# Graph attention on one core: the maxima of all edges by scans over rows of 128 edges, instead of pair by pair inside the loop

## The chip, the cores and the metric

The kernel runs on one core of one Trainium2 chip. The metric is the device time of one execution in microseconds, and the median of several runs is quoted. The core has five engines with queues of their own: TensorE (PE, with its weight loads as PEld), VectorE (DVE), ScalarE (ACT), GpSimd (POOL) and SyncE (SP), which only issues transfers here.

## The reference, cut to what matters

Four graph layers follow one another on 6250 nodes of 128 features, each with a residual and a normalization. There are 200000 edges, sorted by their target `dst`. The change concerns the first layer, an attention over the incoming edges of each node:

```python
z = h @ W.T
e = leaky_relu((z @ w1)[src] + (z @ w2)[dst], 0.01)
m = segment_max(e, dst)
num = exp(e - m[dst])
alpha = num / segment_sum(num, dst)[dst]
h_agg = segment_sum((rel_emb[etype] * alpha)[:, None] * z[src], dst)
```

The later layers are a mean over neighbours, three weighted convolutions, and a layer whose messages are filtered by edge attributes.

## The kernel before, in words

Edges are padded to 196 groups (NG) of 1024 (GE), each of 8 tiles (TILES) of 128 edges. Nodes are 49 blocks (NB) of 128. A *pair* is a group together with one block that its targets touch; registers hold the first and the last block of each group, loaded from `table_dst`. Four groups make a turn (SLOTS), 49 turns the whole (TURNS).

The kernel is a row of stages, each a block in which every engine has its own program, and which ends for all engines together:

1. A prelude and the products z. The scores of source and target are two more columns of z.
2. The building of two dense adjacency matrices: DVE writes one-hots into `ring` (lines 829, 832, 843), PE multiplies them (913), ACT moves the windows (961, 977). Beside this POOL gathers the rows z[src] of every group from DRAM (520), having copied eight indices per partition (516), and stores them as `z_edges` (505). After the last tile one window is mended, and SP stores it (780).
3. The attention (lines 1030 to 1350), which the change rewrites.
4. The dense products of layers two and three, from 5051 us on.
5. The last layer, over edges sorted by source (lines 1748 to 1868). Its sums (373, 379, 386) have the same form as those of the attention.

Inside the attention, the loop over groups does everything for a group's pairs. For the maxima, ACT makes `away`, a large number where an edge's target is another node (1094), and `mask_t`, the one-hot of targets with nodes in partitions (1099); PE spreads the source scores over all partitions (1169, 1175); DVE subtracts and takes the maximum over 1024 edges (1300). Small DVE operations fold that into a running maximum per node, split in three bf16 parts `q` (1305 to 1325). PE then *looks*: eight products of `mask_t` with `q` bring target score and maximum back to the edges (1189). DVE forms e - m (1333 to 1342), ACT takes the exponential (1149) and that of the step of the running maximum (1150). POOL multiplies by the relation weight (1046), ACT scales the group's rows in eight operations (1106). At last come the sums: DVE makes two half one-hots of 128x512 (379), PE multiplies them with the rows in fp32 (1206), and DVE adds the result to the node's sum, rescaled by the step of its maximum (1269, 1271). PE takes the looks of a group before the sums of the group before it, and DVE likewise. POOL issues the loads of `rows` (1034), SP those of `dst_bc` (427), the group's targets broadcast to all partitions.

## Time and profile before

| what | value |
|---|---|
| median of three runs | 9425.4 us (9416.35 to 9429.57) |
| span of the profiled execution | 9422.5 us |
| PE, DVE, ACT, POOL busy | 7624.8, 4037.7, 3255.1, 5567.4 us |
| mean granted clock of PE | 0.888 |
| attention stage | 3207.9 to 5050.2 us of the span |

The span runs from the first to the last instruction of the profiled execution; the trace gives no other time for that execution. The busy times are sums over stages with different limits, so a stage's own busy times and waits are to be read for what it is worth.

### The profile page before, as it was taken

How to read it: one execution, taken by the hardware profiler on the slowest of the kernel's cores; microseconds unless marked ns; L12 is line 12 of the kernel's file. 1: busy time of each engine (PE TensorE's matmuls, PEld its weight loads, DVE VectorE, ACT ScalarE, POOL GpSimd, SP SyncE). 2: the span in 40 equal slices, each digit the busy share in tenths (PEclk: the TensorE clock that was granted, in tenths of full speed). 3: DMA queues.
4: the chain of work that ended last, by engine and by line, in shares of the span. 5: the costliest groups of instructions: out<-in, count | busy, mean ns of one | idle time of the engine just before them, and what ended most of it. 6: DMA issues, size and time to landing. Idle time of an engine off the chain costs nothing. (4 is left out here: it accounts for less than half of the span.)

```text
span 9422.5 us, 155371 instructions
## 1 busy us (share of the span) xinstructions
PE 7624.8 (81%) x38400; PEld 4762.1 (51%) x38401; DVE 4037.7 (43%) x9289; ACT 3255.1 (35%) x5403; POOL 5567.4 (59%) x5492
## 2 busy tenths in 40 slices
PE   1998888888888576666667999999999888888886
PEld 1554444444444366555554444444444655566664
DVE  5887777774444366666654110000011332332333
ACT  4012334565555476666552000000000332332332
POOL 4888788877777010000003666676766677777775
PEclk6999999999999766666667999999999999999998
DMA  4233445566666443333325999999998322322222
GB/s 121 75 105 123 150 162 177 201 231 219 212 223 224 160 145 129 118 112 106 99 93 197 332 322 345 337 334 337 330 339 289 94 78 76 78 78 78 78 77 67
DMA packets 563155, 1661.17 MB, mean 176 GB/s; under 512 B 115314, under 2 KB 312030, under 8 KB 519495
## 3 DMA queue, kind: packets, MB, share of 16 engines
q1 hardware_dynamic: 352666, 1182.75, 35.8%
q0 software_dynamic: 206976, 473.99, 16.9%
q8 instruction: 104, 1.70, 0.1%
q10 hardware_dynamic: 3312, 1.94, 0.1%
q14 instruction: 97, 0.79, 0.0%
HBM read 1174.46 MB, written 483.82 MB: 176 GB/s over the span
## 5 line engine op out<-in xcount | busy, mean ns | idle before, releaser
L913 PE MATMUL wide<-ring 128*128 128x392 bf16 x14112 | 2501.0, 339 | 496.2 <-DVE ring L843 259.5
L520 POOL DMA_INDIRECT z_got<-z_table,z_idx x1568 | 2113.4, 1348 | 597.6 <-issue 430.2
L913 PEld LDWEIGHTS wide<-ring 128*128 128x128 bf16 x14112 | 1408.5, 100 | 1588.5 <-issue 820.9
L1672 POOL DMA_INDIRECT sorted_recs<-dn_rec_in,type_f x1568 | 1512.1, 964 | 735.2 <-issue 444.9
L1763 POOL DMA_INDIRECT l_rows<-h_table,l_recs x1568 | 1558.6, 994 | 520.1 <-issue 477.5
L1487 PE MATMUL wide<-stream,X 128*128 128x512 f32 (+1 forms) x2548 | 1048.1, 571 | 23.5 <-DVE X L1613 17.8
L1046 POOL TENSOR_TENSOR row_scale<-rows,rel 128x8 f32<-128x8 f32 x196 | 38.9, 198 | 1451.2 <-ACT m_scale L1150 1451.2
L1206 PE MATMUL wide<-rows,onehot 128*128 128x130 f32 x3904 | 845.0, 403 | 42.7 <-issue 21.1
L373 PE MATMUL wide<-l_rows,l_onehot 128*128 128x128 f32 x3904 | 579.3, 310 | 366.6 <-DVE X L386 366.6
L1206 PEld LDWEIGHTS wide<-rows,onehot 128*128 128x128 f32 x3904 | 788.0, 308 | 91.8 <-issue 91.5
L1862 DVE TENSOR_TENSOR l_rows<-l_filters,l_rows 128x1024 f32<-128x1024 f32 x196 | 240.3, 1226 | 1327.9 <-DMA l_rows<-h_table,l_recs 1310.5
L1487 PEld LDWEIGHTS wide<-stream,X 128*128 128x128 f32 x2548 | 468.3, 191 | 569.4 <-issue 549.8
L373 PEld LDWEIGHTS wide<-l_rows,l_onehot 128*128 128x128 f32 x3904 | 530.9, 218 | 409.9 <-DVE X L386 409.9
L832 DVE TENSOR_TENSOR ring<-ring,parts 128x1536 bf16<-128x1536 bf16 (+1 forms) x394 | 692.5, 1758 | 65.9 <-issue 65.9
L1658 DVE TENSOR_TENSOR A<-A,wide 128x512 f32<-128x512 f32 (+1 forms) x13 | 8.5, 657 | 1564.4 <-PE wide L1450 1564.4
L829 DVE TENSOR_TENSOR ring<-iota_h,src_r 128x512 bf16<-128x512 f16 (+1 forms) x394 | 271.6, 689 | 948.4 <-PE wide L913 883.2
L961 ACT COPY wide<-zero_f 128x784 f32<-128x784 f32 x788 | 642.1, 815 | 66.8 <-PEq L567 17.0
L977 ACT COPY A<-wide 128x784 f32<-128x784 f32 x392 | 318.1, 812 | 938.9 <-PE wide L913 916.0
L843 DVE TENSOR_SCALAR ring<-iota_h,slot_at 128x784 bf16<-128x784 f16 (+1 forms) x1568 | 596.2, 442 | 0.0
L977 ACT COPY H<-wide 128x784 f32<-128x784 f32 x392 | 318.1, 812 | 723.0 <-PE wide L913 715.5
L1487 PE MATMUL wide<-stream,H 128*128 128x512 f32 (+1 forms) x1274 | 522.5, 570 | 4.8 <-DMA stream<-w_dense 4.8
L1828 ACT COPY l_attr_t<-wide 64x1024 f32<-64x1024 f32 x196 | 197.2, 1006 | 950.5 <-PE wide L1781 950.5
(262 smaller groups left out, 8640.2 us busy)
## 6 DMA issues: line engine op xcount, KB each, us to landing
stream<-w_dense SPq DMA_DIRECT2D x252, 1792.0 KB, 9.5
stream<-c_dense SPq DMA_DIRECT2D x84, 1792.0 KB, 9.2
z_edges<-z_got POOLq DMA_DIRECT2D x196, 528.0 KB
rows<-z_edges POOLq DMA_DIRECT2D x196, 528.0 KB
dst_bc<-in_dst_row SPq DMA_DIRECT2D x196, 512.0 KB, 3.6
c_dense<-A SPq DMA_DIRECT2D x49, 1568.0 KB
w_dense<-A SPq DMA_DIRECT2D x49, 1568.0 KB
c_dense<-H SPq DMA_DIRECT2D x49, 1568.0 KB
```

The costliest lines, as they stand in the source:

```text
L373: ins = e.matmul(sums_bank[:, 0:width], lhsT=onehot[:, t, :], rhs=group_rows[:, t, 0:width], start=(t == 0), stop=(t == TILES - 1))
L520: e.indirect_dma_start(out=z_got[:, s, t, :], out_offset=None, in_=z_table, in_offset=bass.IndirectOffsetOnAxis(ap=z_idx[:, s, t:t + 1], a ...
L829: e.tensor_tensor(to[:, :, 0, :], iota_h[:, 0:P].unsqueeze(1).to_broadcast([P, n, P]), src_r[:, bass.ds(t, n)].unsqueeze(2).to_broadcast([ ...
L832: e.tensor_tensor(to[:, :, 1:4, :], to[:, :, 0:1, :].to_broadcast([P, n, 3, P]), parts[:, bass.ds(t, n), :].unsqueeze(3).to_broadcast([P, ...
L843: e.tensor_scalar(ring[:, at:at + spans * WC], iota_h[:, 0:spans * WC], slot_at[:, bass.ds(t + k, 1)], None, ALU.is_equal).then_inc(s_made, 1)
L913: ins = e.matmul(banks[:, bass.ds(to[v], 1), int(m > 0), 0:WC].rearrange("p a x -> p (a x)"), lhsT=slots[:, k, m * P:(m + 1) * P], rhs=slo ...
L961: e.copy(pairs[k].rearrange("p (a x) -> p a x", a=2)[:, :, 0:WC], zero_f[:, 0:1].unsqueeze(2).to_broadcast([P, 2, WC])).then_inc(s_gone, 1)
L977: e.copy(staging[k][:, :, :, WN * n:WN * (n + 1)], window(n % 4))
L1206: ins = e.matmul(to, lhsT=onehot[:, t, :], rhs=rows[:, s, t, 0:SW_], start=(t == 0), stop=(t == TILES - 1))
L1487: ins = e.matmul(agg_bank[first % 2][:, 0:w], lhsT=stationary[p][:, b, :], rhs=stream[:, l % STREAMS, 0:w // HB, k, :], start=(b == 0), st ...
L1672: e.indirect_dma_start(out=sorted_recs, out_offset=bass.IndirectOffsetOnAxis(ap=pos_i[:, g * TILES + t:g * TILES + t + 1], axis=0), in_=re ...
L1763: e.indirect_dma_start(out=rows[:, k, t, :], out_offset=None, in_=h_table, in_offset=bass.IndirectOffsetOnAxis(ap=recs[:, k, t, R_DST:R_DS ...
```

## The change

All maxima are found ahead of the sums, once for the whole graph, and the loop over pairs is split into two loops with a chain of wide operations between them.

- *Layout.* A tile is now 128 consecutive edges, where it had been every eighth edge of a group. Rows of `z_edges` have 130 columns, no longer 132, as the bf16 parts of the score are gone.
- *Building.* POOL keeps the eight source scores of each group in `s_all` with one more copy per group. The register arithmetic for the windows is changed (a mask instead of an addition on PE; one more operation per window on ACT), and the windows start two further on.
- *First loop.* DVE makes the target mask with one comparison per pair, from 16-bit targets into two alternating buffers; PE makes eight products of three columns per pair with the parts of the target score; ACT copies the result once per two groups. SP loads `dst_bc` at half the bytes into four slots.
- *Chain.* The scores are turned so that each partition holds rows of 128 consecutive edges, forward and reversed (13 blocks each way). Scans take the running maximum inside a row, a scan over the row ends carries it from row to row through DRAM, and a second scan finishes it. The two directions are turned back and their maximum is the maximum of the edge's target. Groups from the first unsorted one on would take a slower path; for sorted targets this is the last group alone. Then one exponential for all edges, and `rel` is multiplied by it.
- *Second loop.* SP loads the rows, POOL scales a group's 128x1024 values in one product, ACT puts the exponentials into one column, DVE makes the half one-hots and adds each pair's sums with one plain addition, PE does the sums. Nothing is rescaled.

The core of the diff (lines that go are shown in the building alone; those of the old loops stand in the kernel above):

```diff
                 e.sem_inc(note["pool"], 1)
+                e.tensor_copy(s_all[:, bass.ds(g * TILES, TILES)], z_got[:, s, :, S_SRC]).then_inc(s_kept_s, 1)
                 e.dma_start(z_edges[bass.ds(g, 1), :, :, :].rearrange("a p t w -> (a p) t w"), z_got[:, s, :, :]
                             ).then_inc(s_zput[s], 16)
...
+                        e.wait_ge(s_kept_s, i * 2 + s)
...
-                    e.reg_add(gone, bases[k], spans)
+                    e.reg_alu(gone, bases[k], WINDOW_BITS, op=ALU.bitwise_and)
+                    if spans > 2:
+                        e.reg_add(gone, gone, spans - 2)
                     e.wait_ge(s_gone, gone)
...
+        def load_turn(e, i, regs):
+            e.load([r for pair in regs for r in pair], table_dst[0:1, bass.ds(i * (2 * SLOTS), 2 * SLOTS)])
...
             @block.gpsimd
             def _(e):
+                e.wait_ge(s_w_, 1)
                 with e.Fori(0, TURNS) as i:
                     for s in range(SLOTS):
+                        e.wait_ge(s_rows[s], (i + 1) * 16)
                         e.sem_inc(note["pool"], 1)
+                        e.tensor_tensor(rows[:, s, :, 0:F], rows[:, s, :, 0:F],
+                                        rel[:, bass.ds(i * (SLOTS * TILES) + s * TILES, TILES)].unsqueeze(2
+                                        ).to_broadcast([P, TILES, F]), ALU.mult).then_inc(s_scaled, 1)
...
+                with e.Fori(0, TURNS) as i:
+                    for s in range(SLOTS):
+                        e.wait_ge(s_free[s], i + 1)
+                        e.sem_inc(note["sp"], 1)
+                        e.dma_start(rows[:, s, :, :],
+                                    z_edges[bass.ds(i * SLOTS + s, 1), :, :, :].rearrange("a p t w -> (a p) t w")
+                                    ).then_inc(s_rows[s], 16)
...
+                with e.Fori(0, TURNS) as i:
+                    for s in range(SLOTS):
+                        e.wait_ge(s_rows[s], (i + 1) * 16)
+                        e.sem_inc(note["act"], 1)
+                        e.copy(rows[:, s, :, F], s_all[:, bass.ds(i * (SLOTS * TILES) + s * TILES, TILES)]
+                               ).then_inc(s_col, 1)
 
...
+                with e.Fori(0, TURNS) as i:
+                    load_turn(e, i, regs)
+                    for s in range(SLOTS):
+                        h = s // 2
...
+                        lo, hi = same_range(e, regs[s])
+                        with e.Fori(lo, hi) as b:
+                            e.reg_add(c, c, 1)
+                            e.reg_alu(mask_side, c, 1, op=ALU.bitwise_and)
+                            e.wait_ge(s_ot, c)
+                            e.sem_inc(note["pe"], 1)
+                            at = e.snap(mask_side, min_val=0, max_val=1) * GE
+                            for t in range(TILES):
+                                to = (s % 2) * LOOK + 3 * t
+                                ins = e.matmul(bank[h][:, to:to + 3], lhsT=mask_t[:, bass.ds(at + t * P, P)],
+                                               rhs=flat(s_dst_p[:, bass.ds(b, 1), 0:3]), start=False, stop=False,
+                                               skip_group_check=True)
+                            ins.then_inc(s_look, 1)
+                        if s % 2:
+                            e.matmul(bank[6][0:1, 0:1], lhsT=one_col[:, 0:1], rhs=one_col[:, 0:1], start=True,
...
+                with e.Fori(0, TURNS) as i:
+                    load_turn(e, i, regs)
+                    for s in range(SLOTS):
+                        lo, hi = same_range(e, regs[s])
+                        e.wait_ge(s_scaled, i * SLOTS + (s + 1))
+                        e.wait_ge(s_col, i * SLOTS + (s + 1))
+                        e.sem_inc(note["pe"], 1)
+                        with e.Fori(lo, hi):
+                            e.reg_add(c2, c2, 1)
+                            e.reg_alu(side, c2, 1, op=ALU.bitwise_and)
+                            to = flat(pair_sums[:, bass.ds(e.snap(side, min_val=0, max_val=1), 1), 0:SW_])
+                            for h in range(2):
+                                e.wait_ge(half_ready[h], c2)
+                                e.sem_inc(note["pe"], 1)
+                                for t in range(4 * h, 4 * h + 4):
+                                    ins = e.matmul(to, lhsT=onehot[:, t, :], rhs=rows[:, s, t, 0:SW_],
+                                                   start=(t == 0), stop=(t == TILES - 1))
+                                ins.then_inc(half_done[h], 1)
+                        e.matmul(bank[6][0:1, 511:512], lhsT=one_col[:, 0:1], rhs=one_col[:, 0:1], start=True, stop=True
+                                 ).then_inc(s_free[s], 1)
+
...
+                with e.Fori(0, TURNS) as i:
+                    load_turn(e, i, regs)
+                    for s in range(SLOTS):
+                        lo, hi = same_range(e, regs[s])
+                        e.wait_ge(s_bc[s], (i + 1) * 16)
+                        e.sem_inc(note["dve"], 1)
+                        with e.Fori(lo, hi) as b:
+                            e.reg_add(c, c, 1)
+                            e.reg_alu(side, c, 1, op=ALU.bitwise_and)
+                            e.wait_ge(s_look, c)
+                            e.sem_inc(note["dve"], 1)
+                            e.tensor_scalar(mask_t[:, bass.ds(e.snap(side, min_val=0, max_val=1) * GE, GE)],
+                                            dst_bc[:, s, :], node_id[:, bass.ds(b, 1)], None, ALU.is_equal
+                                            ).then_inc(s_ot, 1)
+                        e.drain().then_inc(s_bcf[s], 1)
+
...
+                e.wait_ge(s_kept3, 1)
+                e.tensor_reduce(target_scores, targets_3.rearrange("p (n k) -> p n k", k=3), AX, ALU.add)
+                e.drain()
+                e.tensor_tensor(s_all[:, :], s_all[:, :], target_scores, ALU.add)
+                e.tensor_tensor(apart_next[:, 1:LINE], tile_dsts[:, 1, 1:LINE], tile_dsts[:, 0, 0:LINE - 1],
+                                ALU.is_equal)
+                e.memset(apart_next[:, 0:1], 0.0)
...
+                e.memset(half_way[:, 0:P], 0.0)
+                e.drain().then_inc(s_e, 1)
+                apart(apart_next)
...
+                def scan():
+                    e.tensor_tensor_scan(peaks, breaks[:, :], lines, -BIG, ALU.add, ALU.max)
+                    e.drain()
+
+                e.wait_ge(s_lines_in, 1)
+                scan()
+                e.tensor_copy(ends[:, :], peaks.rearrange("p (n x) -> p n x", x=P)[:, :, P - 1])
+                e.drain().then_inc(s_tile, 1)
+                e.wait_ge(s_ends_in, 32)
...
+                e.drain()
+                e.tensor_tensor(brought[:, 1:LINE], top_tile[:, 0:LINE - 1], apart_next[:, 1:LINE], ALU.add)
+                e.memset(brought[:, 0:1], -BIG)
+                e.drain().then_inc(s_topped, 1)
+
...
+                e.wait_ge(s_carried, 1)
+                firsts = lines.rearrange("p (n x) -> p n x", x=P)[:, :, 0]
+                e.tensor_tensor(firsts, firsts, bank[6][:, 0:2 * BLOCKS], ALU.max)
+                e.drain()
+                scan()
+                e.drain().then_inc(s_peaks, 1)
...
+                e.wait_ge(s_back2, 1)
+                e.tensor_tensor(top_of, strays_top, first_bank[:, 0:NT], ALU.max)
+                e.drain()
+                e.tensor_tensor(top_of, top_of, last_bank[:, 0:NT], ALU.max)
+                e.drain()
+                e.tensor_tensor(s_all[:, :], s_all[:, :], top_of, ALU.subtract)
+                e.drain().then_inc(s_under, 1)
                 e.memset(A[:, 0:NB * SW_], 0.0)
                 e.memset(wide2, 0.0)
+                e.wait_ge(s_num, 1)
+                e.tensor_tensor(rel[:, :], rel[:, :], s_all[:, :], ALU.mult)
...
                 def add_pair(e):
                     b = e.snap(last_b, min_val=0, max_val=NB - 1)
+                    new = flat(pair_sums[:, bass.ds(e.snap(other, min_val=0, max_val=1), 1), 0:SW_])
+                    to = A[:, bass.ds(b * SW_, SW_)]
+                    e.tensor_tensor(to, to, new, ALU.add)
 
                 with e.Fori(0, TURNS) as i:
+                    load_turn(e, i, regs)
                     for s in range(SLOTS):
...
-                sums(NG - 1, SLOTS - 1, *same_range(e, regs[-1]))
+                            e.reg_alu(other, c2, 1, op=ALU.bitwise_and)
+                            e.reg_add(c2, c2, 1)
+                            for h in range(2):
+                                e.wait_ge(half_done[h], c2)
+                                e.sem_inc(note["dve"], 1)
+                                if h:
+                                    add_pair(e)
+                                half_onehot(e, h, b,
+                                            dst_f[:, bass.ds(i * (SLOTS * TILES) + s * TILES + 4 * h, 4)].unsqueeze(2)
+                                            ).then_inc(half_ready[h], 1)
+                            e.reg_mov(last_b, b)
```

## Rows read from the trace of the kernel before

**Rows 1.** Part 2 of the page: granted clock of PE in forty slices, in tenths.

```profile
PEclk6999999999999766666667999999999999999998
```

**Rows 2.** Busy time of each engine in three stretches: building, attention, last layer.

```profile
215.00:3207.00 2992.00, 2504.30 (x14124) 1409.79 (x14124) 1949.16 (x2587) 1269.93 (x1569) 2253.89 (x1868) 0.95 0.51 173
3207.90:5055.00 1847.10, 1205.56 (x8208) 1058.42 (x8208) 1145.10 (x4466) 1154.54 (x2841) 148.26 (x392) 0.64 0.35 116
7320.00:9400.00 2080.00, 1680.43 (x10005) 1232.00 (x10005) 647.81 (x1263) 616.41 (x597) 1558.63 (x1568) 0.94 0.29 76
```

**Rows 3.** Timeline, where the attention begins and ends: start us, us, engine, line, operation.

```profile
3077.74 0.58 POOL L505 DMA_DIRECT2D z_edges<-z_got  x1 [9.10 <-DMA z_got<-z_table,z_idx]
...
3203.52 0.51 SPq L780 DMA_DIRECT2D w_dense<-mended  x1
3207.93 0.36 SPq L1061 DMA_DIRECT2D dst_f<-in_dst_c  x1
...
5050.06 0.15 DVE L1271 TENSOR_TENSOR A<-A,wide  x1
```

**Rows 4.** Waits inside the attention: who for whom: us in total, times, longest us.

```profile
PE wide L1189 <- DVE q L1321: 274.9, 96, 3.2
...
DVE onehot L379 <- issue: 146.5, 195, 1.0
...
DVE hid L1300 <- issue: 135.9, 206, 1.5
```

**Rows 5.** Groups by line: tiles, shapes, count | busy us, mean ns | idle before.

```profile
L1206 PE MATMUL wide<-rows,onehot 128*128 128x130 f32 x3904 | 845.0, 403 | 42.7 <-issue 21.1 <-DVE onehot L379 16.7 <-ACT rows L1106 1.9
...
L379 DVE TENSOR_TENSOR onehot<-iota,dst_f 128x512 f32 x488 | 335.6, 688 | 294.6 <-PE wide L1206 148.1 <-issue 146.5
...
L1300 DVE CUSTOM_DVE_ANT_0 hid<-wide,away,small 128x1024 f32<-128x1024 f32 x244 | 313.1, 1283 | 155.9 <-issue 138.1 <-PE wide L1175 16.1 <-ACT away L1094 1.6
...
L1189 PE MATMUL wide<-q,mask_t 128*128 128x6 bf16 x1952 | 85.9, 167 | 323.6 <-DVE q L1321 279.3 <-issue 43.8
```

**Rows 6.** Timeline: eight sums in the attention, then an addition and sums in the last layer.

```profile
3707.26 3.83 PE L1206 MATMUL wide<-rows,onehot 128*128 128x130 f32 x16
...
8002.74 0.28 DVE L386 TENSOR_TENSOR X<-X,wide 128x128 f32 x1
...
8003.07 2.05 PE L373 MATMUL wide<-l_rows,l_onehot 128*128 128x128 f32 x16 [1.35 <-DVE X L386]
```

**Rows 7.** Groups by line, shapes kept apart: DVE's 16-bit comparisons in the building.

```profile
L843 DVE TENSOR_SCALAR ring<-iota_h,slot_at 128x784 bf16<-128x784 f16 x1176 | 417.3, 416 | 0.0
...
L843 DVE TENSOR_SCALAR ring<-iota_h,slot_at 128x1176 bf16<-128x1176 f16 x392 | 179.0, 519 | 0.0
```

**Rows 8.** Groups by line: POOL's arithmetic, and DVE's product of 1024 columns.

```profile
L1862 DVE TENSOR_TENSOR l_rows<-l_filters,l_rows 128x1024 f32<-128x1024 f32 x196 | 240.3, 1226 | 1327.9 <-DMA l_rows<-h_table,l_recs 1310.5 <-ACT l_filters L1840 17.4
...
L516 POOL COPY z_idx<-src_i 128x8 int32 x196 | 114.9, 586 | 118.1 <-POOLq L460 81.2 <-DMA z_edges<-z_got 28.7 <-POOLq L567 7.5
...
L1046 POOL TENSOR_TENSOR row_scale<-rows,rel 128x8 f32<-128x8 f32 x196 | 38.9, 198 | 1451.2 <-ACT m_scale L1150 1451.2
```

**Rows 9.** View of line 516 alone: durations minimum/median/maximum in ns.

```profile
L516 POOL COPY z_idx<-src_i x196: 188/220/1789, 81.9 to 3055.9; 128x8 int32 x196
```

**Rows 10.** Timeline ahead of the building: DVE and POOL at the same moment.

```profile
209.24 1.79 DVE L822 TENSOR_TENSOR A<-A,parts 128x1568 f32<-128x1568 f32 x1
209.29 1.79 POOL L516 COPY z_idx<-src_i 128x8 int32 x1
```

**Rows 11.** Groups by line: prices of wide operations.

```profile
L1840 ACT COPY l_filters<-wide 128x1024 f32<-128x1024 f32 x196 | 198.4, 1012 | 278.4 <-PE wide L1801 278.4
...
L855 DVE TENSOR_TENSOR_SCAN cum<-rel_mask,base 128x1568 f32<-128x1568 f32 x49 | 170.7, 3484 | 7.2
...
L851 DVE TENSOR_TENSOR rel<-rel,rel_mask 128x1568 f32<-128x1568 f32 x40 | 71.7, 1792 | 3.0
```

**Rows 12.** DMA issues: count, KB each, median us from issue to landing.

```profile
dst_bc<-in_dst_row SPq DMA_DIRECT2D x196, 512.0 KB, 3.6
```

More of the change, by code:

```diff
@@ L67 @@
 f16 = mybir.dt.float16
+u16 = mybir.dt.uint16
 i32 = mybir.dt.int32
@@ new lines, in build_program @@
+        half_way = sb("half_way", [P, LINE], of=edges)
+        ends = sb("ends", [P, 2 * BLOCKS], of=edges)
+        ends_t = sb("ends_t", [2 * BLOCKS, P], of=edges)
+        top_node = sb("top_node", [P, NB], of=edges)
+        top_parts = sb("top_parts", [P, NB, 3], bf16, of=edges)
+        look_all = sb("look_all", [P, TILES], of=edges)
+        stray_tab = sb("stray_tab", [1, 2], i32, of=edges)
+        lines = H[:, 0:2 * LINE]
+        line_dst = lines.bitcast(i32)
+        peaks = A[:, 0:2 * LINE]
@@ L1030, in build_program, with tiles_of, line @@
+        def tiles_of(a):
+            return min(P, NT - a * P)
+        def line(d, a):
+            return slice((d * BLOCKS + a) * P, (d * BLOCKS + a + 1) * P)
+        chunks = [slice(n, min(n + CH, LINE)) for n in range(0, LINE, CH)]
         with nc.Block() as block:
@@ new lines, in _ @@
+                e.wait_ge(s_peaks, 1)
+                for a in range(BLOCKS):
+                    w = tiles_of(a)
+                    ins = e.matmul(last_bank[:, a * P:a * P + w], lhsT=peaks[:, line(1, BLOCKS - 1 - a)],
+                                   rhs=flip[:, 0:w], start=True, stop=True)
+                ins.then_inc(s_way, 1)
+                for a in range(BLOCKS):
+                    w = tiles_of(a)
+                    e.transpose(first_bank[:, a * P:a * P + w], peaks[0:w, line(0, a)], ident[0:w, 0:w])
```

642 lines of the change are left out of this document (305 added, 337 removed).

## The prediction

> **What bounds the kernel now.** I read the slices of the page first: PE's clock is 9 tenths before and after the attention and 6 to 7 tenths in it [rows 1], so this is a stage of its own. The busy times by stretch say why [rows 2]: in 1847 us PE is busy 1206, DVE 1145, ACT 1155 and POOL 148 us, and the mean granted clock is 0.64, which is a mixture of the 1.2 and 2.4 GHz levels, while the other two stretches stand at 0.94 and 0.95. Nobody is full: the stage is a ring. The stage's ends come from the timeline [rows 3]: it begins with SP's first load at 3207.9 us and ends with the last sum at 5050.2 us, 1842 us for 196 groups, 9.4 us each. The waits name the ring [rows 4]: PE's looks wait for DVE's maxima (275 us in 96 long waits), because the maximum of a pair (a group and a block of 128 nodes) must be known before the exponentials, these before the row scaling, and this before the sums. The list by line gives the counts [rows 5]: 244 pairs (L1300, x244), 488 half one-hots, 1952 looks, and 1952 sums of two instructions each.
>
> What the change takes out is thus a ring of 9.4 us a group. What it puts in are three passes, one after another: masks and looks for all groups, a short serial chain of scans, and a sums pass in which nothing waits for a maximum. I price the passes and compare their sum with 1842 us.
>
> **Start, 30 us.** The first vector work needs line_dst (1.7 MB). Loads of 512 KB land in 3.6 us [rows 12], so I put some 10 us for it. Then DVE does about nine operations of 1650 to 3300 columns ahead of the masks; a two-operand one of 1568 columns is 1.79 us [rows 11], together 18 us with drains. I take 30 us (25 to 40).
>
> **Masks and looks, 350 us.** A mask is one tensor_scalar of 1024 columns, uint16 to bf16; no row shows uint16. The nearest are the 16-bit rows [rows 7]: 784 columns 416 ns and 1176 columns 519 ns, 0.263 ns a column, hence 0.48 us for 1024. The far end is one column in about 1.14 ns, the rate of the 1568-column row [rows 11]: 1.2 us. I take 0.48, since the width is that of rows 7. Entering a group costs DVE sequencer time: the one-hot after a group change waits on issue 146.5 us in 195 times, 0.75 us; between pairs the maximum waits 135.9 us in 206 times, 0.66 us [rows 4]. So: 244 x 0.48 = 117; 196 x (0.75 + 0.2 for the drain and its semaphore) = 186; 48 further pairs x 0.5 = 24; 49 loads of a turn's ranges at 0.5 = 25; together 350 us. PE stays beside it: eight looks were 85.9 us for 244 pairs busy [rows 5], 0.35 us a pair, plus the same loop entry. The dst_bc load is halved to 256 KB and has four slots of 1.8 us, 7 us against 3.6 us for twice the bytes [rows 12], so it is covered; were it not, each missing microsecond is 196 us. Ends: 290 and 530 us (244 x 0.75 us more).
>
> **The scans, 100 us, wholly on the path.** By 1.14 ns a column for DVE and 3484 ns for a scan of 1568 [rows 11]: the reduction of 4704 columns and three operations to the scores, 11 us; 26 transposes and flips of 128 columns at 0.26 us (an eighth of 2.05 [rows 6]; doubled for a low clock), four wide flips and three copies at 1.0 us per 1024 columns [rows 11], 14 us; two scans of 3328 columns 7.4 us each and one of 1664, 3.7 us; four trips through DRAM at about 3 us, 12 us; the flips back 12 us; the maxima, the exponentials, clearing A and the scaling of rel, 15 us; the last group, which always takes the way for unsorted groups, about 5 us of it exposed; the first rows and their scaling 5 us; then two dozen drains and semaphores. Together about 95, taken as 100 us (80 to 140).
>
> **The sums, 907 us.** This is the term that decides. Per pair DVE makes two half one-hots of 0.69 us [rows 5] and one addition of 0.28 us [rows 6]. PE does sixteen instructions, 2.05 us at the high level as the last layer shows, 3.83 us in the attention's mixture [rows 6]. ACT's row scaling (eight operations a group) is gone; in its place POOL multiplies 128x1024 per group. POOL has only 128x8 in this trace, 198 ns [rows 8]. Its ends: the same form on DVE is 1.23 us [rows 8]; a POOL whose 198 ns were all per column would need 25 us. I take 2.45 us, twice the row of DVE, which is the nearest; the doubling assumes that POOL reads its two operands one after the other. Does that lie beside DVE's one-hots? A row says no: POOL's copy of 128x8 takes 220 ns at the median [rows 9], but one that began 0.05 us after a DVE tensor_tensor with two operands in SBUF lasted 1.79 us and ended with it [rows 10]. The one-hots have two operands in SBUF, so I let POOL and DVE take turns in both directions; the rows show only POOL waiting, as no POOL operation before is long enough to hold DVE. A group with one pair then costs 2.45 + 2 x 0.69 + 0.28 = 4.11 us, with PE's 2.05 (or 3.83) us and DVE's loop entry under it; each of the 48 further pairs is PE's 2.05 us: 196 x 4.11 + 48 x 2.1 = 907 us. The loads of rows (520 KB, four slots of 4.6 us a group) move from POOL's queue to SP's, where nothing but later loads stands behind a wait for a free slot, and are covered. PE's new waits, for POOL's product and ACT's column of exponentials, are in this cycle already; ACT has only that column per group.
>
> The Trainium skill, page "SBUF — State Buffer", section "Who interferes with whom", states this turn-taking: a Vector instruction with two SBUF inputs contends with a GpSimd instruction that reads SBUF, and whoever is first holds the pair for its whole instruction. It adds the direction that no row shows, DVE held by a long POOL product, and it exempts the addition, whose second operand is in PSUM. By the page the sum stays 907 us; without it the first rival below stands.
> The page "GPSIMD Engine Reference", section "Performance versus the Vector engine", gives 4497 ns for a two-operand fp32 operation of 2048 columns; an estimate from it is 2.25 us for 1024, and the pass would be 868 us.
>
> **The gather while the graph is built, 10 us.** POOL gets one copy of eight scores per group, the same size as L516, which means 586 ns there, as it waits behind DVE [rows 8, 10]; with its register operation about 0.65 us, 188 times in this stretch, 122 us. POOL's last put is at 3077.7 us, and SP's last store of the mended window begins at 3203.5 us [rows 3]: 125 us of cover, just enough. I put 10 us; with 0.9 us per group it would be 50. PE's and ACT's register operations stay under waits they have already.
>
> **Sum.** 30 + 350 + 100 + 907 + 3 for the last addition = 1390 us for the stage, 452 less than 1842; with 10 us for the gather 442 us. The profiled span is 9422.5 us, the median of the runs 9425.4 us, 3 us around it. 9422.5 - 442 + 3 = 8983.5, taken as 8980 us.
>
> **Rivals.**
> 1. POOL's product runs beside the one-hots after all. Then DVE's own loop bounds the pass: 0.75 + 2 x 0.69 + 0.3 = 2.43 us a group, 48 pairs at 2.1, turn loads 25 us: 602 us, total 8675 us. For it: only one direction is shown. Against it: [rows 10]. Chance 0.15.
> 2. POOL is near DVE's row, 1.23 us: 196 x 2.89 + 101 = 667 us, total 8740 us. For: the nearest row. Against: POOL's 198 ns for eight columns is slow already. Chance 0.12.
> 3. The masks go one column at a time, as uint16 is no float: 183 us more, 9165 us. Chance 0.1.
> 4. PE becomes the bound, with the clock at its lower level through the sums: 244 x 3.83 + 196 x 0.35 = 1003 us, total 9080 us. For: PE is busy only some 2.6 of 4.6 us. Against: the last layer idles in each group too, at 0.94 [rows 2]. Chance 0.08.
> 5. The other side: POOL's product is so slow that the pass is POOL's alone. Slower than before from 442 us more, that is 2.45 + 442/196 = 4.7 us an operation; at 5.5 us it is 9580 us. For: 198 ns for eight columns leaves room up to 25 us. Against: the time need not grow with the columns from there. Chance 0.05.
> 6. The change falls short of what it says: unsorted groups are taken although dst is sorted. All 196 would then do about four full-width operations per pair twice over, some 244 x 6 us = 1460 us, near 10440 us. dst is sorted in the inputs and the pad rises; chance 0.01.
>
> **How the numbers follow.** The forecast, with its own range of 8850 to 9120 us, has 0.49; rivals 1 to 4 (0.45) are all faster than before, 5 and 6 (0.06) slower. The range of 8640 to 9200 us takes in the forecast and rivals 1 to 4, and leaves out the last two and the tails of the others. Faster by over 0.2% (which is what a measurement of this kernel can tell): 0.93; within: 0.01; slower: 0.06.
>
> **What would show it.** Masks: L843-like durations of 0.48 us for 128x1024 and a first pass of about 350 us. Scans: about 100 us without a loop. Sums: POOL's product near 2.4 us, one-hots with idle time before them that ends with POOL, 4.6 us a group, and a granted clock above 0.64. It is wrong if one-hots start while a POOL product runs and lasts (rival 1), if the masks show 1.2 us, or if POOL's last put moves the end of the building by more than 50 us.

## The result

The changed kernel takes 9087.95 us (median of four runs, 9084.82 to 9094.62) where the kernel before took 9421.4 in the same session: a ratio of 0.9648, 95% interval 0.9634 to 0.9661. The forecast was 8980 us. The gain is 333 us where 442 were forecast. The profiled execution took 9088.31 us with a span of 9086.6; stages are read from it.

The first view is part 2 of the page of the changed kernel: the busy tenths of PE and its granted clock in forty slices. It answers [rows 1].

```profile
PE   1998888888888835467769999999998888888786
PEclk6999999999999955598999999999998999999998
```

The low clock now stands in three slices, and the sums behind them are granted 8 or 9 tenths. The next view cuts the attention into its three passes (looks, scans, sums). The columns are start and end, length, busy time of PE, PE's weight loads, DVE, ACT and POOL (instructions in brackets), PE's granted clock, DMA share, GB/s.

```profile
3252.00:3799.00 547.00, 281.54 (x2050) 210.94 (x2050) 118.66 (x245) 39.22 (x196) 0.00 (x0) 0.50 0.32 98
3799.00:3884.00 85.00, 20.73 (x107) 16.31 (x107) 54.16 (x37) 7.18 (x10) 1.05 (x1) 0.62 0.14 48
3884.00:4706.00 822.00, 589.28 (x4100) 523.70 (x4100) 550.85 (x733) 39.38 (x192) 405.41 (x196) 0.93 0.39 124
```

The passes' borders come from the timeline of the changed kernel (start us, us, engine, line, operation): SP's first load, DVE's first mask, the reduction of the looks, the first one-hot, the last addition. They answer [rows 3].

```profile
3224.57 0.36 SPq L1070 DMA_DIRECT2D H<-in_dst_lines  x1
...
3251.66 0.49 DVE L1327 TENSOR_SCALAR mask_t<-dst_bc,consts 128x1024 uint16 x1 [2.08 <-issue]
...
3798.62 5.05 DVE L1333 TENSOR_REDUCE half_way<-A 128x1568 f32<-128x4704 f32 x1 [4.16 <-ACTq L1139]
...
3884.30 1.09 DVE L377 TENSOR_TENSOR onehot<-iota,dst_f 128x512 f32 x1 [1.90 <-issue]
...
4705.91 0.29 DVE L1446 TENSOR_TENSOR A<-A,wide  x1 [1.66 <-PE wide L1270]
```

Differences of these rows, against the terms of the forecast:

| term | forecast us | measured us | measured less forecast |
|---|---|---|---|
| later start of the attention | +10 | 3224.57 - 3207.93 = 16.6 | +7 |
| start, to the first mask | 30 | 27.1 | -3 |
| masks and looks | 350 | 547.0 | +197 |
| scans | 100 | 85.7 | -14 |
| sums and last addition | 910 | 821.9 | -88 |
| all behind the attention | 0 | (9086.6 - 4706.2) - (9422.5 - 5050.2) = 8.1 | +8 |

The sum of the last column is 107 us; 8983.5 + 107 is 9090.5, 2 us above the profiled execution. One large term missed by more than half, and an error of the other sign happened to hide nearly half of that: the total is closer than its terms by luck. The experiments are about these two.

**The looks.** By line (busy us, mean ns, then the idle time before and who ended it):

```profile
L1187 PE MATMUL wide<-s_dst_p,mask_t 128*128 x1952 | 265.6, 182 | 260.5 <-issue 209.4 <-ACT wide L1127 41.6 <-DVE mask_t L1327 9.3
L1327 DVE TENSOR_SCALAR mask_t<-dst_bc,consts 128x1024 uint16 x244 | 118.6, 486 | 426.3 <-PE wide L1187 423.3 <-issue 3.0
```

The two waits that bind them (us in total, times, longest us):

```profile
DVE mask_t L1327 <- PE wide L1187: 423.3, 242, 2.9
PE wide L1187 <- issue: 209.4, 187, 2.0
```

And the view of the looks' own line (durations minimum/median/maximum in ns; PEldq is the sequencer ahead of the weight loads):

```profile
L1187 PEld LDWEIGHTS wide<-s_dst_p,mask_t x1952: 102/104/106, 3252.5 to 3797.5; 128*128 x196
L1187 PEldq FUSED_REGOPS  x1708: 46/46/62, 3252.6 to 3797.4; - x190
L1187 PEldq ALU_OP  x244: 36/36/36, 3252.5 to 3796.5; - x122
```

DVE's masks are what was forecast (486 ns), but DVE waits for PE 242 times. PE waits for almost nothing that the profile shows ("issue"). Its sequencer has 1708 register operations in front of the 1952 weight loads, seven for each of the 244 pairs. The timeline gives the pace: eight looks take 1.08 us, and 0.8 to 1.1 us lie between the end of eight and the next (2.2 to 2.3 us where a new turn of four groups begins; 1.15 us in the mean).

```profile
3401.55 1.02 PEld L1187 LDWEIGHTS wide<-s_dst_p,mask_t 128*128 x8 [0.88 <-issue]
3401.58 1.08 PE L1187 MATMUL wide<-s_dst_p,mask_t 128*128 x8 [0.82 <-issue]
3403.03 0.49 DVE L1327 TENSOR_SCALAR mask_t<-dst_bc,consts 128x1024 uint16 x1 [1.42 <-PE wide L1187]
3403.69 1.04 PEld L1187 LDWEIGHTS wide<-s_dst_p,mask_t 128*128 x8 [0.90 <-issue]
```

The price of 0.35 us came from [rows 5]. The same view of that line in the kernel before shows what the forecast did not look at, that its weight loads have no register operation beside them: there was one mask buffer, at a fixed address.

```profile
L1189 PEld LDWEIGHTS wide<-q,mask_t x1952: 95/104/113, 3236.5 to 5037.8; 128*128 128x128 bf16 x196
L1189 PE MATMUL wide<-q,mask_t x1952: 165/167/185, 3236.5 to 5037.8; 128*128 128x6 bf16 x196
```

Register operations do stand beside weight loads elsewhere in the kernel before, most of them in the building, where the address of the result is held in a register:

```profile
L913 PEldq FUSED_REGOPS  x5488: 46/46/57, 218.8 to 3169.1; - x196
```

But there are 5488 of them for 14112 loads, and the matmuls there last 339 ns in the mean, so they say little about one ahead of each short look.

**The sums.** The three groups of the sums that matter, which answer [rows 5, 6, 8], busy us and mean ns as above:

```profile
L377 DVE TENSOR_TENSOR onehot<-iota,dst_f 128x512 f32 x488 | 510.2, 1054 | 166.4 <-PE wide L1270 154.2 <-issue 11.9
L1064 POOL TENSOR_TENSOR rows<-rows,rel 128x1024 f32<-128x1024 f32 x196 | 406.5, 2074 | 1128.5 <-DVEq L1433 720.4 <-DMA rows<-z_edges 407.5 <-issue 0.2
L1446 DVE TENSOR_TENSOR A<-A,wide x245 | 69.7, 285 | 106.3 <-PE wide L1270 99.6 <-issue 6.7
```

And one group's turn in the timeline:

```profile
4201.53 2.05 PE L1270 MATMUL wide<-rows,onehot 128*128 128x130 f32 x16 [0.96 <-DVE onehot L377]
4201.67 0.20 ACT L1159 COPY rows<-s_all 128x8 f32 x1 [2.97 <-DMA rows<-z_edges]
4201.80 1.99 POOL L1064 TENSOR_TENSOR rows<-rows,rel 128x1024 f32<-128x1024 f32 x1 [1.12 <-DMA rows<-z_edges]
4203.06 1.28 DVE L377 TENSOR_TENSOR onehot<-iota,dst_f 128x512 f32 x1 [1.02 <-PE wide L1270]
4204.64 2.05 PE L1270 MATMUL wide<-rows,onehot 128*128 128x130 f32 x16 [0.96 <-DVE onehot L377]
```

A one-hot that is 0.69 us by [rows 5] averages 1.05 us. The one at 4203.06 begins 1.26 us after POOL's product and takes 1.28 us, 0.6 us more than 0.69, and ends 0.55 us after the product. That it is held by the product is a reading here; experiments 3 and 5 test it. The group's turn in these rows is 3.11 us (4201.53 to 4204.64), not 4.11.

### The profile page after: what moved, and what is told of

It reads as the page before. It is cut to its first block and busy times, and to the rows that moved or that the text cites. A ratio compares the mean times of both kernels' runs of the same rounds, so it can differ in the third digit from the quotient of the medians.

```text
span 9086.6 us, 142024 instructions
## 1 busy us (share of the span) xinstructions
PE 7316.5 (81%) x36451; PEld 4454.8 (49%) x36452; DVE 3635.6 (40%) x5857; ACT 2187.3 (24%) x2963; POOL 5913.6 (65%) x5492
## 5 line engine op out<-in xcount | busy, mean ns | idle before, releaser
L1064 POOL TENSOR_TENSOR rows<-rows,rel 128x1024 f32<-128x1024 f32 x196 | 406.5, 2074 | 1128.5 <-DVEq L1433 720.4
L1270 PE MATMUL wide<-rows,onehot 128*128 128x130 f32 x3904 | 572.8, 299 | 251.0 <-DVE onehot L377 229.5
L1270 PEld LDWEIGHTS wide<-rows,onehot 128*128 128x128 f32 x3904 | 508.2, 205 | 290.8 <-issue 287.2
L377 DVE TENSOR_TENSOR onehot<-iota,dst_f 128x512 f32 x488 | 510.2, 1054 | 166.4 <-PE wide L1270 154.2
L1605 PE MATMUL wide<-stream,A 128*128 128x512 f32 (+1 forms) x1274 | 523.1, 570 | 3.6 <-DMA stream<-w_dense 3.6
```

Source lines behind the costliest of these rows:

```text
L377: return e.tensor_tensor(onehot[:, 4 * h:4 * h + 4, :], iota[:, bass.ds(b * P, P)].unsqueeze(1).to_broadcast([P, 4, P]), ids.to_broadcast( ...
L1064: e.tensor_tensor(rows[:, s, :, 0:F], rows[:, s, :, 0:F], rel[:, bass.ds(i * (SLOTS * TILES) + s * TILES, TILES)].unsqueeze(2).to_broadcas ...
L1270: ins = e.matmul(to, lhsT=onehot[:, t, :], rhs=rows[:, s, t, 0:SW_], start=(t == 0), stop=(t == TILES - 1))
L1605: ins = e.matmul(agg_bank[first % 2][:, 0:w], lhsT=stationary[p][:, b, :], rhs=stream[:, l % STREAMS, 0:w // HB, k, :], start=(b == 0), st ...
```

## Experiments

All are built from the changed kernel; ratios are against the kernel before.

**1. Fixed mask buffers.** The buffer follows the slot, so PE's weight addresses are fixed, and DVE waits by group. The address to which DVE writes its mask becomes fixed as well; experiment 2 leaves that one as it was.

```diff
-                            at = e.snap(mask_side, min_val=0, max_val=1) * GE
-   ... lhsT=mask_t[:, bass.ds(at + t * P, P)], ...
+                            at = (s % 2) * GE
+   ... lhsT=mask_t[:, at + t * P:at + (t + 1) * P], ...
...
-                            e.wait_ge(s_look, c)
+                            e.wait_ge(s_look, looked[s % 2])
+                            e.reg_add(c, c, 1)
+                            e.reg_add(looked[s % 2], c, 1)
```

> The changed kernel with one edit: the two mask buffers are taken by the slot's parity, known when the program is written, and no longer by the count of pairs. So the eight weight loads of a pair's looks have fixed addresses and carry no register operation; VectorE's second pair of a group waits for PE's looks of the first, as both now use one buffer. All else is as in the changed kernel, whose looks pass took 547 us, with 1.08 us for a pair's eight looks and 0.85 us between pairs. Theory A (the looks are slowed by the register operation that each weight load carries): a pair's looks fall to about 0.35 us, the gap stays near 0.85, the pass takes 196 x (0.35 + 0.85) + 48 x 1.5 + 49 x 1.2 = 365 us (340 to 400), and the run about 8905 us. Rival B (the pass is bound by the loops' control on PE's sequencer, and register operations only fill time that would be lost anyway): the looks shorten but the gap grows by as much, the pass stays at 500 us or more, and the run at 9040 or more. Rival C (VectorE's masks become the bound, as the second pair of a group now waits in both directions): the pass takes 400 to 480 us and PE waits mostly for the mask.

Measured: 8884.63 us, ratio 0.9435 (0.9419 to 0.9452). The pass runs from 3243.38 to 3595.40, 352 us. The looks' group:

```profile
L1185 PE MATMUL wide<-s_dst_p,mask_t 128*128 x1952 | 90.8, 169 | 253.7 <-DVE mask_t L1325 218.6 <-ACT wide L1127 35.1
```

The view of their line:

```profile
L1185 PEldq FUSED_REGOPS  x244: 46/46/56, 3244.1 to 3594.1; - x122
```

And a stretch of the timeline, with the first two masks of the next turn:

```profile
3401.94 0.49 DVE L1325 TENSOR_SCALAR mask_t<-dst_bc,consts 128x1024 bf16<-128x1024 uint16 x1 [0.70 <-issue]
3402.72 0.37 PE L1185 MATMUL wide<-s_dst_p,mask_t 128*128 x8 [0.68 <-ACT wide L1127]
3403.13 0.48 DVE L1325 TENSOR_SCALAR mask_t<-dst_bc,consts 128x1024 bf16<-128x1024 uint16 x1 [0.70 <-PE wide L1185]
...
3405.37 0.49 DVE L1325 TENSOR_SCALAR mask_t<-dst_bc,consts 128x1024 bf16<-128x1024 uint16 x1 [1.76 <-issue]
...
3406.79 0.48 DVE L1325 TENSOR_SCALAR mask_t<-dst_bc,consts 128x1024 bf16<-128x1024 uint16 x1 [0.93 <-PE wide L1185]
```

Eight looks take 0.37 us and PE now waits for DVE. Theory A stands and B falls: the gap did not grow. What C feared is there in part, PE waits mostly for the mask, but at 352 us and not at 400 or more. DVE sets the pace: its masks follow one another after 0.70 us, whether the trace names PE or nothing as the cause, after 0.93 us for a group's second pair, and after 1.76 us where a turn begins.

**2. One address for all eight looks.** The address stays in a register, but is worked out once a pair.

```diff
-   ... lhsT=mask_t[:, bass.ds(at + t * P, P)], ...
+   ... lhsT=mask_t[:, bass.ds(at, P)], ...
```

> The changed kernel with the eight looks of a pair all reading the first of the eight masks, so that one register-held address serves eight weight loads in place of eight addresses; so seven of eight looks fetch a wrong tile's scores, and the attention's weights are other numbers. The buffers are still chosen by the count of pairs. Theory A (what costs is working out a new register-held address for each load): a pair's looks fall from 1.08 us to 0.35 to 0.5 and the looks pass from 547 us to 360 to 440. Rival B (a weight load with any register-held address is slow, new or not): the looks stay at 1.0 us or more and the pass at 530 or more.

Measured: 8907.96 us in a single execution; the pass runs from 3253.15 to 3614.04, 361 us. The view of the looks' line:

```profile
L1187 PEld LDWEIGHTS wide<-s_dst_p,mask_t x1952: 102/104/108, 3254.0 to 3613.0; 128*128 x196
L1187 PEldq ALU_OP  x244: 36/36/36, 3254.0 to 3612.8; - x122
```

And one pair in the timeline:

```profile
3402.41 0.35 PE L1187 MATMUL wide<-s_dst_p,mask_t 128*128 x8 [0.97 <-ACT wide L1127]
```

The seven register operations a pair are gone, and the looks take 0.35 us. So a register-held address as such is not the cost; a new one for each load is. Rival B falls. (1.08 - 0.35) / 7 is 0.10 us for each such operation, more than twice the 46 ns that its own row shows. A load reads 104 ns at the median in all three programs; without the operations eight of them overlap in 0.29 us (timelines of experiments 1 and 2), with them eight take 1.02 us. Why 46 ns cost that overlap is not shown.

**3. POOL's product on one tile of eight.** The other seven tiles of the rows are not scaled.

```diff
-   e.tensor_tensor(rows[:, s, :, 0:F], rows[:, s, :, 0:F], rel[... TILES ...], ALU.mult)
+   e.tensor_tensor(rows[:, s, 0:1, 0:F], rows[:, s, 0:1, 0:F], rel[... 1 ...], ALU.mult)
```

> The changed kernel with GpSimd's product in the sums cut to one tile of eight (128 x 128 elements in place of 128 x 1024); so seven of eight tiles of the rows aren't scaled, and their sums are other numbers. In the changed kernel the sums took 823 us, the product 2.07 us a group, and a one-hot 1.05 us on average. Theory A (GpSimd's product and VectorE's one-hots take turns): one-hots fall to 0.69 us, a group of one pair takes about 1.02 + 0.45 + 0.69 + 0.3 = 2.5 us in place of 3.1, and the pass 196 x 2.5 + 48 x 2.1 = 590 us (560 to 650); the run about 8855 us. Rival B (the pass waits for its rows to arrive from memory): the one-hots fall but the sums stay above 750 us, with PE waiting for rows. Rival C (the product's own length in the chain from a row's arrival to PE, without turn-taking): the pass falls to about 600 us as in A, but one-hots were already short, so their mean falls by less than 0.1 us.

Measured: 8922.46 us, ratio 0.947 (0.9454 to 0.9486); sums 663 us (3883.25 to 4546.7). The groups:

```profile
L377 DVE TENSOR_TENSOR onehot<-iota,dst_f 128x512 f32 x488 | 338.4, 693 | 215.2 <-PE wide L1270 207.8 <-issue 7.4
L1064 POOL TENSOR_TENSOR rows<-rows,rel 128x128 f32<-128x128 f32 x194 | 91.0, 469 | 563.7 <-DMA rows<-z_edges 563.7
```

One-hots are back at 0.69 us, so B and C fall. The pass misses the 560 to 650 us named for A by 13 us, and the run its 8855 us by 67: a turn of a group is 2.5 us as forecast, but the first group of each turn of four, behind a load of ranges, costs PE about 1 us more, which the expectation left out (in experiment 4's trace the sums begin at 4203.15, 4205.67, 4208.18 and then 4211.68).

**4. The scaling on ScalarE.** Eight activations a group with a scale column; POOL does nothing.

```diff
+                        e.copy(rel_now[:, s, :], rel[:, bass.ds(i * (SLOTS * TILES) + s * TILES, TILES)])
+                        e.drain()
+                        for t in range(TILES):
+                            ins = e.activation(rows[:, s, t, 0:F], rows[:, s, t, 0:F], ACT.Copy,
+                                               scale=rel_now[:, s, t:t + 1])
+                        ins.then_inc(s_scaled, 1)
```

> The changed kernel with the rows' scaling moved from GpSimd to ScalarE: per group one copy of eight scale columns to a fixed place and eight Copy activations of 128 x 128 with such a column as scale; GpSimd does nothing in the sums. The whole computation is done. By the changed kernel's rows (a copy of 128 x 48 took 0.20 us, one of 128 x 784 0.815) an activation takes about 0.27 us, so ScalarE needs 8 x 0.27 + 2 x 0.2 + about 0.3 of waits = 2.9 us a group. Theory A (turn-taking of GpSimd and VectorE makes the sums long): one-hots at 0.69 us, the sums bound by ScalarE at 196 x 2.9 = 570 to PE's ring 590 us, up to 680 where both limits meet; the run 8855 to 8945. Rival B (ScalarE is slower than GpSimd's 2.07 us and becomes the bound with its waits): the sums stay at 780 us or more, ScalarE busy over 80% of them. Rival C (rows' loads bound): 780 or more, with ScalarE and PE waiting for rows.

Measured: 8908.13 us, ratio 0.9454 (0.9439 to 0.947); sums 662 us (3876.78 to 4538.4). The groups:

```profile
L1159 ACT ACTIVATE rows<-rows,rel_now 128x128 f32<-128x128 f32 x1564 | 478.5, 388 | 13.4
L377 DVE TENSOR_TENSOR onehot<-iota,dst_f 128x512 f32 x488 | 335.8, 688 | 224.9 <-PE wide L1271 221.6 <-issue 3.3
```

Theory A again. An activation reads 388 ns, not 0.27 us, but eight of them follow each other in 2.45 us, so ScalarE stays under the ring.

**5. One operand of the one-hots in PSUM.** POOL's whole product stays; only the place from which DVE reads the targets' numbers changes. This tells turn-taking at operands in SBUF from mere company.

```diff
+                e.tensor_copy(ids_bank, dst_f[:, :])
+                e.drain()
...
-       dst_f[:, bass.ds(i * (SLOTS * TILES) + s * TILES + 4 * h, 4)].unsqueeze(2)
+       ids_bank[:, bass.ds(i * (SLOTS * TILES) + s * TILES + 4 * h, 4)].unsqueeze(2)
```

> The changed kernel with the targets' numbers that the one-hots of the sums compare with copied once to PSUM (1.8 us), so that VectorE's one-hot has one input in SBUF and one in PSUM; PE's free mark goes to another bank. GpSimd's product stays whole. The whole computation is done. Theory A (the one-hots wait for GpSimd because both of their inputs come from SBUF): one-hots fall from 1.05 us to at most 0.80 beside a full product, the product to 1.9 us, and the sums from 822 us to 660 to 700; the run to about 8940. Rival B (any VectorE operation is held up while GpSimd reads and writes SBUF): one-hots stay above 0.95 and the sums above 780. Rival C (an operand in PSUM slows the one-hot itself by more than it saves): one-hots all lengthen evenly, to 0.9 or more, also where GpSimd is idle.

Measured: 8931.29 us, ratio 0.9482 (0.9466 to 0.9498); sums 662 us (3885.73 to 4547.5). The groups:

```profile
L1065 POOL TENSOR_TENSOR rows<-rows,rel 128x1024 f32<-128x1024 f32 x196 | 371.7, 1897 | 1005.0 <-DVEq L1436 721.8 <-DMA rows<-z_edges 283.2
L377 DVE TENSOR_TENSOR onehot<-iota,wide 128x512 f32 x488 | 333.6, 684 | 226.5 <-PE wide L1271 224.6 <-issue 2.0
```

The view of POOL's line alone (minimum/median/maximum ns):

```profile
L1065 POOL TENSOR_TENSOR rows<-rows,rel x196: 1884/1897/1903, 3884.3 to 4537.3; 128x1024 f32<-128x1024 f32 x196
```

And the timeline:

```profile
4201.88 1.90 POOL L1065 TENSOR_TENSOR rows<-rows,rel 128x1024 f32<-128x1024 f32 x1 [3.64 <-DMA rows<-z_edges]
4202.59 0.69 DVE L377 TENSOR_TENSOR onehot<-iota,wide 128x512 f32 x1 [0.64 <-PE wide L1271]
4203.58 2.20 PE L1271 MATMUL wide<-rows,onehot 128*128 128x130 f32 x16 [0.25 <-DVE onehot L377]
```

In it the one-hot at 4202.59 lies wholly inside POOL's product and takes 0.69 us; the product never lasts more than 1.903 us, where in the changed kernel it ran from 1.885 to 2.455. Both directions of the turn-taking are shown, the longer one-hot and the longer product, and both end with one operand's move. Rivals B and C fall.

**6. Both together.** Fixed buffers with ScalarE's scaling, and fixed buffers with PSUM numbers:

> The two edits of the fixed-buffer run and the ScalarE run together: mask buffers by the slot's parity, and the rows scaled by ScalarE. The whole computation is done. Theory A (the two costs lie in different passes and add): looks pass 352 us in place of 547 and sums 662 in place of 822, so 9088 - 195 - 160 = 8733 us, with 15 us of scatter between programs in the stages that aren't touched. Rival B (TensorE's clock falls in one pass as the other gets faster, or a stage behind gives it back): over 8765 us.

> Fixed mask buffers together with the targets' numbers in PSUM; GpSimd scales the rows. The whole computation is done. Theory A: looks pass 352 us, sums 660 to 700 as in the run with PSUM numbers alone, so 9088 - 195 - 140 = 8753 us (8730 to 8775), level with or just behind the variant that scales on ScalarE. Rival B: if the PSUM operand does not free the one-hots, 8880 or more.

Measured: 8720.51 us, ratio 0.9257 (0.9242 to 0.9273), and 8730.1 us, ratio 0.9272 (0.9257 to 0.9288). Both beat the kernel before by about 7% and the changed kernel by 4%. The two windows of the first show looks in 352 us at a granted clock of 0.50, and sums in 664 us at 1.00:

```profile
3241.00:3593.00 352.00, 99.85 (x2050) 78.78 (x2050) 118.54 (x245) 39.22 (x196) 0.00 (x0) 0.50 0.49 150
3676.00:4340.00 664.00, 543.60 (x4100) 485.54 (x4100) 381.87 (x732) 523.90 (x1956) 0.00 (x0) 1.00 0.49 154
```

The costs add, as they lie in different passes; rival B falls.

**7. The copy while the graph is built.** POOL's copy of the scores is left out, and with it the waits for it; the scores are zero instead.

```diff
+   e.memset(s_all[:, :], 0.0)
...
-   e.tensor_copy(s_all[:, bass.ds(g * TILES, TILES)], z_got[:, s, :, S_SRC]).then_inc(s_kept_s, 1)
...
-   e.wait_ge(s_kept_s, i * 2 + s)
...
-   e.wait_ge(s_kept_s, NG + 1)
+   e.wait_ge(s_kept_s, 1)
```

> The changed kernel without GpSimd's copy of each group's scores in the building (the scores are zero in the attention, so its weights are other numbers; the row order, and so the work, is the same). The attention of the changed kernel starts at 3224.6 us, 16.6 us later than that of the kernel before. Theory A (the copy's 0.51 us a group delays the gathers and through them the building): the start goes back to 3208 +- 4 and the run falls by about 16 us, to 9072. Rival B (the copy is covered, as the last put of GpSimd ends 62 us ahead of the stage's end, and the 16.6 us come from PE's own start or gaps): the start stays at 3220 or later, the run at 9083 or more.

Measured: 9069.97 us, ratio 0.9631 (0.9614 to 0.9647). The total fell by 18 us, as A said, but the attention starts at 3223.6 us, as B said, and what lies behind the sums fell from 4380.4 to 4361.1 us, which neither said. So both kernels were traced once more, and then timed against each other:

> The changed kernel once more unchanged, for a second trace. In the first the attention starts at 3224.6 us, the looks pass takes 547 us, the sums 822 us, and what lies behind 4380.4 us. The passes should repeat within 3 us. Theory A (start and rest are properties of the program): 3224.6 +- 3 and 4380 +- 3 again. Rival B (they vary between executions): either differs by 5 us or more, as between the experiments (starts from 3213.9 to 3226.2 us with the same building, rests from 4373 to 4384).

> The kernel without GpSimd's copy of the scores (zero scores in the attention), once more, for a second trace. In the first the attention started at 3223.6 us and what lies behind the sums took 4361.1 us, 19 us less than in the changed kernel, though nothing there was edited. Theory A (the copy lengthens neither): the start is again within the 3214 to 3226 of the programs with the copy, and the rest lies in 4373 to 4384 this time. Rival B (leaving the copy out shortens the rest, by a way that isn't known): the rest is again 4361 +- 4.

> The changed kernel unchanged, in five rounds beside the kernel without the copy on one chip. In two earlier traces the attention starts at 3224.6 and 3224.8 us, and what lies behind the sums takes 4380.4 and 4387.2 us; the ratio to the kernel before was 0.9648. It should repeat: a ratio of 0.9635 to 0.966.

> The kernel without GpSimd's copy (zero scores in the attention), in five rounds beside the changed kernel. The two earlier traces disagree on the place: start 3223.6 and 3212.0 us, rest 4361.1 and 4377 us. Theory A (the copy costs about 16 us, wherever it shows): the median is 10 to 25 us below the changed kernel's on this chip. Rival B (scatter): within 8 us of it.

Measured in five rounds on one chip: 9092.83 us with the copy (ratio 0.9652, 0.9639 to 0.9665), 9070.04 without (0.9628, 0.9615 to 0.9641), 23 us apart, as theory A of the last expectation says. The single executions ahead of these gave 9098.06 and 9065.19 us. The three traces of each:

| | attention starts at, us | sums, us | behind the sums, us |
|---|---|---|---|
| with the copy | 3224.6, 3224.8, 3215.6 | 821.9, 825.1, 833.5 | 4380.4, 4387.2, 4379.6 |
| without | 3223.6, 3212.0, 3214.6 | 822.9, 814.6, 823.2 | 4361.1, 4377.0, 4371.1 |

In the second trace of the changed kernel what lies behind the sums takes 6.8 us more than in the first, so its rival B, variation between executions, stands. One and the same program starts its attention at times 9 to 12 us apart, so the 16.6 us of the first pair of traces carry no verdict on the copy's delay. Its sums scatter by 12 us as well, and in the last pair of traces they hold 10 of the 20 us between the two spans. Behind the sums the difference has one sign in all six; but the programs of experiments 1 to 6, which all have the copy, take 4373.1 to 4383.8 us there, and the 4377.0 us without it lies among them, as theory A of the second trace without the copy said (the start, 3212.0, is 2 us outside of what it said). POOL's gathers there are shorter without the copy, though their code is the same. By line, in the third trace with the copy:

```profile
L1881 POOL DMA_INDIRECT l_rows<-h_table,l_recs x1568 | 1568.2, 1000 | 520.1 <-issue 477.2 <-DMA l_recs<-sorted_recs 42.6 <-DMA l_rows<-h_table,l_recs 0.3
L1790 POOL DMA_INDIRECT sorted_recs<-dn_rec_in,type_f x1568 | 1523.8, 972 | 721.7 <-issue 445.1 <-DMA dn_rec_in<-in_records 276.3 <-DMA sorted_recs<-dn_rec_in,type_f 0.3
```

And in the third without:

```profile
L1880 POOL DMA_INDIRECT l_rows<-h_table,l_recs x1568 | 1553.9, 991 | 520.2 <-issue 477.6 <-DMA l_recs<-sorted_recs 42.6
L1789 POOL DMA_INDIRECT sorted_recs<-dn_rec_in,type_f x1568 | 1509.3, 963 | 741.9 <-issue 444.7 <-DMA dn_rec_in<-in_records 297.0 <-DMA sorted_recs<-dn_rec_in,type_f 0.3
```

1568 times 9 ns are 14 us in either pass, though the stretch differs by 8.5 us between these two traces. The copy does not go with the longer gathers throughout: those of `l_rows` read 993 ns in experiment 4, which has it, and 995 ns in the second trace without it. Why they differ is not settled.

## Why the forecast came out as it did, step by step

- **The ring goes, three passes come.** As forecast: no wait for a maximum is left, and the stage fell from 1842 to 1482 us (3224.57 to 4706.2).
- **Start, 30 us.** 27.1 us.
- **Masks.** The price from [rows 7] held (0.486 against 0.48 us), so rival 3 is out.
- **Looks: the step that failed is "PE stays beside it".** The 0.35 us a pair was taken from weight loads at a fixed address. In the change each of the eight addresses is a sum with a register; a pair takes 1.08 us, PE's loop control comes on top of it, and the pass is PE's at 547 us. That is beyond the far end (530 us) given for this term, which thought only of DVE. The 350 us, worked out from DVE's side, are close to what the pass takes once PE is out of the way, 352 us in experiment 1, but partly by luck: entering a group costs DVE 0.70 us there and not 0.95, a second pair 0.93 and not 0.5, and a turn's load of ranges about 1.06 and not 0.5. The diff showed the address; the rows of the kernel before that are shown here have no register operation in front of each short product, and so not its price, but that was itself to be read, in the view of one line.
- **Scans, 100 us.** 85.7 us; only the last group went the way for unsorted groups, so rival 6 is out.
- **Sums: the mechanism was right, its size was off.** Turn-taking in both directions is shown (experiments 3 and 5), so rival 1 is out, and so is rival 2: undisturbed, POOL's product takes 1.9 us, not 1.23. The forecast took 2.45 us and stacked product, one-hots and addition in every group, which is 907 - 602 = 305 us above rival 1, its own sum without turn-taking. Measured, the turn-taking cost 822 - 662 = 160 us. The product is shorter, and much of it holds nobody: POOL works 406.5 us, but the one-hots are only 510.2 - 333.6 = 177 us longer than in experiment 5, and DVE stands 154.2 + 99.6 us, 1.04 us a pair, waiting for PE. The mean turn of a group is (822 - 48 x 2.5) / 196 = 3.6 us in place of 4.11, with 2.5 us taken for a second pair as in experiment 5. An error the other way is hidden in this: without turn-taking the pass takes 662 us and not 602, as second pairs cost 2.5 us and not 2.1, and a turn's first group about 1 us more. The forecast looked for one-hots with idle time before them that ends with POOL; the trace shows the hold as a longer one-hot instead. So the sign named for rival 1, a one-hot that starts while a product runs, is there by the letter (at 4203.06); only its length tells the two apart.
- **The Trainium skill**, page "SBUF — State Buffer", section "Who interferes with whom", states that a Vector instruction with at most one SBUF input, outside certain modes, does not contend with GpSimd. The trace agrees: a one-hot takes 684 ns with the numbers in PSUM against 1054 with both operands in SBUF, and the addition, which has an operand in PSUM in both programs, 289 and 285 ns. The estimate of 2.25 us for the product, from the page "GPSIMD Engine Reference" of the Trainium skill, section "Performance versus the Vector engine", is above the 1.90 us of experiment 5.
- **Clock.** Rival 4 is out: 0.93 is granted in the sums, and 1.00 where they are shorter. The looks run at 0.50, which is the 1.2 GHz level, and at it eight of them take 0.35 us in experiment 2, as they did before.
- **Building, +10 us.** 16.6 us later in the first pair of traces; the start of one program scatters by 9 to 12 us, and the kernel before has one trace only. That the program without the copy is some 20 us faster in all is measured; where the time lies is open.
- **Rest of the kernel, 0.** 8 us in the first pair of traces, less than the scatter of this stretch among the programs with the copy (4373.1 to 4387.2 us).

Rival 5 is out with the product's 1.9 us. Since +197 and -88 us partly cancel, the total was nearer than its terms were.

## What to carry to other kernels

Before a duration is carried from one loop to another, look whether the addresses are formed in the same way: eight short matmuls whose weights lie at eight register-held addresses took three times as long as eight at one, and two buffers chosen by the loop's position cost nothing. Before work goes to GpSimd beside a VectorE loop, ask where both operands of VectorE's instructions lie; one of them in PSUM took the whole collision away. And when steps of a ring are added up, subtract what runs while the ring waits for somebody else.

## What was not expected of the hardware

- A register operation in front of a weight load reads 46 ns, but costs the chain of loads 0.10 us each (experiments 1 and 2).
- A one-hot can be held until it reads 2.44 us (the longest in the sums of the changed kernel) by a product that takes 1.90 us undisturbed, and the product in its turn is lengthened by up to 0.55 us.
- With POOL's product on one tile, with the numbers in PSUM, or with ScalarE in POOL's place, the sums take the same time within 2 us (661.6 to 663.4): what is left is the ring of PE and DVE, 2.5 us a pair and about 1 us more at each turn's first group (in experiment 5 the one-hots wait 224.6 us for PE, and PE 103.2 us for them).
- The same gathers on POOL read 987 to 1004 ns in programs that differ elsewhere; 1568 times 17 ns are 27 us.
